# VectorE builds the next indicator ahead of the message, and two bias products become one

**Profiler page.** How to read it: one execution, slowest core, us unless ns; L and a number is a source line. 1 busy time by engine, 2 the same in 40 slices (tenths; PEclk the granted TensorE clock), 3 DMA queues, 4 the chain that set the end, 5 groups by cost and what they waited for, 6 DMA issues and landing times. The chain is left out here.

```text
span 2300.5 us, 41215 instructions
## 1 busy us (share of the span) xinstructions
PE 1925.9 (84%) x10226; PEld 1592.2 (69%) x10226; DVE 1593.9 (69%) x3624; ACT 1353.8 (59%) x2428; POOL 1464.5 (64%) x991
## 2 busy tenths in 40 slices
PE   4686899889888988898889888988897486899878
PEld 3465677767766776677677767776776365688668
DVE  6555777777767776777677767777775467899745
ACT  2333766676667666666666666667665364566423
POOL 2122887788788877887788778878887460355400
PEclk9898999999999999999999999999999796899979
DMA  8656888988898889888888898889887881000002
GB/s 293 276 227 175 155 148 147 180 155 150 143 179 149 152 144 176 157 146 147 172 155 149 144 171 159 149 142 181 152 149 123 244 285 55 1 0 0 20 19 94
DMA packets 306121, 337.28 MB, mean 147 GB/s; under 512 B 35430, under 2 KB 269399, under 8 KB 305808
## 3 DMA queue, kind: packets, MB, share of 16 engines
q0 software_dynamic: 112896, 102.81, 37.8%
q1 hardware_dynamic: 187088, 227.31, 32.2%
q10 hardware_dynamic: 5888, 4.40, 0.8%
HBM read 179.32 MB, written 155.07 MB: 145 GB/s over the span
## 5 line engine op out<-in xcount | busy, mean ns | idle before, releaser
L911 POOL DMA_INDIRECT sums<-summed,out_idx x784 | 1261.3, 1609 | 334.3 <-issue 178.8
L966 PE MATMUL bank<-wf,hidT 128*128 128x256 f32 x3136 | 791.1, 380 | 0.0
L966 PEld LDWEIGHTS bank<-wf,hidT 128*128 128x128 f32 x3136 | 541.0, 190 | 52.6
L1057 ACT ACTIVATE hidT<-bank,bf 128x512 f32<-128x512 f32 x392 | 269.4, 687 | 447.8 <-PE bank L944 446.3
L1182 DVE TENSOR_TENSOR msg<-bank,gathered 128x512 f32<-128x512 f32 x392 | 271.1, 692 | 353.7 <-PE bank L966 340.9
L954 PE MATMUL bank<-window,spread 128*128 128x256 f32 x784 | 205.5, 344 | 198.4 <-DVE spread L1146 186.2
L954 PEld LDWEIGHTS bank<-window,spread 128*128 128x128 f32 x784 | 121.9, 189 | 297.0 <-DVE spread L1146 187.5
L1151 DVE TENSOR_TENSOR msg_low<-msg,msg_high 128x512 fp32r<-128x512 f32 x392 | 271.5, 693 | 48.4 <-ACT msg_high L1076 22.5
L964 PE MATMUL bank<-gnn_bf_halves,ones 128*128 128x256 f32 x784 | 295.8, 377 | 0.0
L1083 ACT ACTIVATE gathered<-bank 128x512 f32<-128x512 f32 x392 | 232.6, 593 | 51.9 <-PE bank L954 49.3
L1076 ACT ACTIVATE msg_high<-msg 128x512 fp32r<-128x512 f32 x392 | 246.9, 630 | 20.2 <-DVE msg L1182 19.7
(11 more groups left out here) (327 smaller groups left out, 2847.5 us busy)
## 6 DMA issues: line engine op xcount, KB each, us to landing
window<-xn_halves SPq DMA_DIRECT2D x392, 128.0 KB, 3.6
sums<-gate SPq DMA_DIRECT2D x32, 800.0 KB, 10.0
src_row<-id_rows SPq DMA_DIRECT2D x98, 256.0 KB, 4.5
dst_row<-id_rows SPq DMA_DIRECT2D x196, 128.0 KB
part<-sums SPq DMA_DIRECT2D x48, 512.0 KB, 6.0
attr<-attr_T SPq DMA_DIRECT2D x588, 40.0 KB
xn_halves<-xn_halves SPq DMA_DIRECT2D x7, 1792.0 KB, 6.5
sums<-summed,out_idx POOLq DMA_INDIRECT x784
```

Source lines behind the costliest of these rows:

```text
L911: nc.gpsimd.indirect_dma_start(g.sums_dram[k], bass.IndirectOffsetOnAxis(ap=out_idx[:, ET * c + t:ET * c + t + 1], axis=0), summed[c % 2][ ...
L966: mm = T.matmul(out, hidT[:, j // 2, f, ds((2 * (j % 2) + t) * P, P)], g.wf2[:, f, :], start=False, stop=f == CB - 1)
L1057: A.activation(hidT[:, h, f, :], hps[:], ACT.Silu, bias=g.bf1[:, f:f + 1]).then_inc(hid_ready, 1)
```

**Old kernel.**

- median of 3 runs: 2307.29 us (2301.31 to 2310.48)
- profiled execution: 2302.29 us, its span 2300.5 us
- PE busy: 1925.9 us (84%)
- DVE busy: 1593.9 us (69%)
- ACT busy: 1353.8 us (59%)
- POOL busy: 1464.5 us (64%)
- mean granted TensorE clock: 0.959

**Task.**

```python
filt = silu(rbf @ Wf1 + bf1) @ Wf2 + bf2          # per edge
msg = x[col] * filt                                # col = dst, sorted
agg = segment_sum(msg, row)                        # row = src
...
return out * gate @ Wproj + bproj                  # mixing part
...
return out_x @ W_out + b_out                       # slices
```

**Change tried.** On VectorE, the indicator that is for two pairs ahead is written before the message of the present pair and no longer after it. In three places, the bias of two tiles is brought into a PSUM bank by one matmul of 512 columns, whose moving operand is the same row block read twice by a zero stride, instead of by one matmul of 256 columns for each tile.

```diff
+def for_tiles(row, n):
+
+    return row[:].unsqueeze(1).to_broadcast([BIAS_ROWS, n, C])
...
+                T.matmul(fps[j % 2][:], g.ones2[:], for_tiles(g.bf2, 2), start=True, stop=False)
                 for t in range(2):
                     out = fps[j % 2][:, ds(t * C, C)]
-                    T.matmul(out, g.ones2[:], g.bf2[:], start=True, stop=False)
                     for f in range(CB):
                         mm = T.matmul(out, hidT[:, j // 2, f, ds((2 * (j % 2) + t) * P, P)], g.wf2[:, f, :],
-                                      start=False, stop=f == CB - 1)
+                                      start=False, stop=t == 1 and f == CB - 1)
...
+                    T.matmul(bankK[:, 0:len(pair_tiles(k)) * C], g.ones2[:], for_tiles(g.bproj, len(pair_tiles(k))),
+                             start=True, stop=False)
                     for n, t in enumerate(pair_tiles(k)):
                         out = bankK[:, ds(n * C, C)]
-                        T.matmul(out, g.ones2[:], g.bproj[:], start=True, stop=False)
...
             def chunk(i, p, last, work):
                 c = 2 * i + p
                 for j in range(PAIRS):
-                    message(c, j)
                     if j < 2:
                         indicate(c, j + 2)
                     elif not last:
                         indicate(c + 1, j - 2)
+                    message(c, j)
                     if not last:
                         equal(i + p, 1 - p, j)
                     low_half(c, j)
...
-                nc.tensor.matmul(out, g.ones2[:], g.b_out[:], start=True, stop=False)
+                if u % 2 == 0:
+                    n = min(2, NT - u)
+                    nc.tensor.matmul(yps[u // 2 % 8][:, 0:n * C], g.ones2[:], for_tiles(g.b_out, n), start=True, stop=False)
```

More of the change, by code:

```diff
@@ L1034, in output @@
                     pe.wait_ge(t_free, T_PER * s + T_PER)
+                    T.matmul(bankK[:, 0:len(pair_tiles(k)) * C], g.ones2[:], for_tiles(g.bproj, len(pair_tiles(k))),
+                             start=True, stop=False)
                     for n, t in enumerate(pair_tiles(k)):
                         out = bankK[:, ds(n * C, C)]
-                        T.matmul(out, g.ones2[:], g.bproj[:], start=True, stop=False)
                         for f in range(CB):
                             mm = T.matmul(out, gate[:, f, ds(t * P, P)], g.wproj[:, f, :],
-                                          start=False, stop=f == CB - 1)
+                                          start=False, stop=t == pair_tiles(k)[-1] and f == CB - 1)
                     mm.then_inc(k_made, 1)
@@ L2036, in _ @@
                         mm = nc.tensor.matmul(out, x[u % 2][:, q, :], y[:, q, :], start=False,
-                                              stop=x is w_low and q == HGB - 1)
+                                              stop=(u % 2 == 1 or u == NT - 1) and x is w_low and q == HGB - 1)
                 mm.then_inc(multiplied, 1)
```

**After the run.** The kernel now needs 2.8% less time.

| | before | after |
|---|---|---|
| median | 2306.32 us (4 runs) | 2241.14 us (4 runs, 2239.14 to 2243.95) |
| ratio to before | | 0.9719 (95% interval 0.9696 to 0.9742) |
| span of the profiled execution | 2300.5 us | 2242.2 us |
| a pair, 300 to 1000 us (700 us over half the scatters) | 4.01 us (349) | 3.85 us (364) |
| first to last scatter | 1570.7 us | 1505.1 us |

The account below looks back on a forecast made before the run. The prediction took the message stage's loop as the pace before and GpSimd's 3.8 us a pair as the floor after: 0.23 us by 392 pairs is 90 us, so 2307 less about 84 gives 2223 us, range 2170 to 2285.

Parts of the forecast that it names:

- The loop of message, indicator, gather and filter: Message stage: VectorE's message, then indicator, TensorE's gather, then filter products, which the next message awaits; about 4.03 us a pair.
- GpSimd's issue of scatters is the floor after the swap: Message stage: GpSimd needs 1599 ns and 0.30 us of issue per scatter, 3.8 us a pair, which stops the gain.
- The gain of 0.23 us a pair, 90 us, less about 6 for waits on landing scatters: Message stage: 0.23 us by 392 pairs is 90 us, some lost again to scatter landings; 2307 less about 84.
- The loop itself could fall by 0.45 us: Message stage: without TensorE's wait for the indicator, 0.45 us a pair, the loop could reach 3.58 us.
- The idle time ahead of the message: VectorE idled 1.48 us before the message, 0.74 where less is free; this was to hold the indicator's 0.35 us.
- The way to a slower kernel: VectorE late in each second pair, indicator delaying the message 0.35 us: 69 us over 196 pairs, 2375 us; slower 0.06.
- Joined bias products: Bias matmuls, one of 512 columns for two of 256: one weight load and some 0.02 us a pair saved.
- The DMA engines, 0.88 busy: Message stage: their load may take back some of the 90 us, through a few more waits for earlier scatters to land.

**Why the prediction was right, and where a size was off.**

Forecast were 2223 us, in a range of 2170 to 2285; measured were 2241.14. The gain forecast was 84 us, the measured one 65.

In what follows, a pair is two tiles of 128 edges; the gather products are those by which TensorE multiplies a window, a block of node rows, with the indicator that VectorE writes; the message is VectorE's product of the gathered rows and of TensorE's filter products; a scatter is one indirect DMA of GpSimd, which adds the sums of a tile to a table.

The main cause of the gain is that VectorE writes the indicator of two pairs ahead before the message and no longer behind it, so that TensorE's gather products no longer wait for a message that itself waits for the filter products; and the gain ends where GpSimd puts out scatters almost without a pause, one in 1.922 us instead of 2.006. With the swap alone the kernel took 2239.17 us, 0.9702 of before; with the joined bias products alone 2306.42 us, 0.9990; and in the old order, with four indicator buffers and the indicator written three pairs ahead, 2236.79 us, 0.9690.

- *The loop of message, indicator, gather and filter paces the kernel before.* Right. TensorE's wait for the indicator between 300 and 1700 us went from 164.5 to 31.1 us (with what the profile puts down to issue, from 175.8 to 59.3), and the message's wait for the filter products from 295.6 to 43.4 us. With half of the scatters left out, the kernel before took 2292.44 us and still 4.00 us a pair, so GpSimd was not what held it, though it cost 14 us.
- *GpSimd's issue of scatters is the floor after the swap.* Right. With half of the scatters left out, the changed kernel fell from 2241.14 to 2184.92 us. With every window loaded twice, 15% more bytes in all, it took 2245.34 us. Between 300 and 1700 us GpSimd was in a scatter or its issue for 97% of the time, and after the last gather, while TensorE, VectorE and ScalarE stood still, it went on with 11 scatters in 20 us, as in the 20 us before. GpSimd's own work explains all of these. That the landing of the scatters' own transfers takes part was not tested apart; GpSimd waited for it 18.1 us in 1400.
- *The gain of 0.23 us a pair, 90 us, less about 6 for waits on landing scatters.* The mechanism held; this term was sized too large. It took 4.03 us for a pair before, where 700 us over 349 scatters, two a pair, are 4.01, and 3.80 for the floor, where its own figures (1599 ns and 33.3 us in 109) give 3.81 and the scatters of the changed kernel ran at 2 x 1.922 = 3.84. The real term is 0.084 us by 783 scatters, 65.6 us. The floor was reckoned with one mean scatter and one mean issue and nothing between; in the changed kernel a scatter with its issue is 1.91 us, and what waits remain for sums, for row numbers and for landed scatters bring it to 1.922.
- *The loop itself could fall by 0.45 us, the whole of TensorE's wait for the indicator, to 3.58.* This step was wrong, though GpSimd's floor hid it. With half of the scatters left out, the swap brought a pair from 4.00 to 3.72 us, by 0.28 and not by 0.45. A wait removed in a loop was not won in full here. What took its place is open: in those two kernels VectorE's wait for ScalarE's high half of the message rose from 17.9 to 152.6 us between 300 and 1700 us, and TensorE was 0.94 busy after the swap (659.45 of 700 us); which of the two sets the 3.72 was not isolated.
- *The idle time ahead of the message holds the indicator's 0.35 us, even where less is free.* Right for calm pairs, with 1.02 us of idle left between indicator and message in one of them. Not where the output stage, other work woven into the same loop, has a part on VectorE: in one such pair the message began 1.05 us after the filter products were done, and TensorE still waited 0.48 us for the indicator. The way to a slower kernel that the prediction named, where VectorE is late and the indicator delays the message by its 0.35 us, can thus arise in single pairs; over the stage the time fell all the same.
- *Joined bias products are worth next to nothing.* Right: ratio 0.9990 (0.9979 to 1.0002) alone. The 0.02 us a pair put on them came with no working; over 392 pairs they would be 8 us or 0.34%, more than this interval allows.
- *The DMA engines, 0.88 busy, take some of it back, about 6 us.* Hardly. The changed kernel's waits of scatters for earlier ones to land were 18.1 us in 1400, against 18.0 before. With every window loaded twice they were 30.3 us, and the time stayed within the intervals. By the Trainium skill, page "Perfetto Trace Analysis", section "Identifying the Most-Contended Engine", the busy share of 16 DMA engines misleads and the HBM's use is to be read in its place. The trace agrees: 164 GB/s at a share of 0.90 left room for 197.

Where the rest of TensorE's head start went can be read at the end of the message stage: the last gather started 84.0 us earlier, the last scatter 62.8 us earlier. The sums that TensorE had made ahead lay in their buffers while GpSimd worked off its queue; from 1700 to 1720 us TensorE, VectorE and ScalarE were not busy at all, and GpSimd was for 16.83 of the 20 us.

The mechanism of the forecast was right. Its too fast loop did the time no harm, because GpSimd's floor of 3.84 us lies above both the 3.58 us forecast for the loop and the 3.72 us measured.

**What to carry to other kernels.**

What this kernel showed can be tried in others. When an engine's in-order program holds both an item that others need early and one that itself waits long, put the one whose inputs are ready first; the trace shows the case as an idle time ahead of the first and a wait elsewhere for the second. Before adding up the gain, find the next limit: for each other engine, its busy time plus its issue gaps for one unit of work (here 1.61 + 0.31 us for a scatter), and let the gain end there. To tell an engine's issue from a shortage of transfer capacity, double other transfers and leave the issue as it is.

When two traces are compared, add the waits under "issue" and under a neighbouring instruction to those under the releaser. With the bias products joined and the old order kept, the wait for the indicator seemed to halve, from 164.5 to 87.5 us; all waits of the gather products together were 175.2 us against 175.8.

**What the runs showed of the hardware that was not expected.**

The busy share of the DMA engines grew far less than their traffic. With every window loaded twice, the message stage moved 197 GB/s instead of 164, a fifth more, while the share went from 0.90 to 0.98 and the time stayed (2245.34 against 2241.14 us, within the intervals). A share of 0.9 was no sign of a limit here.

The joined bias product, with its row block read twice by a zero stride, took 399 ns on average for 512 columns, and two of 256 columns 377 ns each, whose records overlap with those of the products behind them. It did no harm and brought no time: from the first bias product's start to the end of the last filter product of a pair it was 2.12 us before (1004.10 to 1006.22 in its trace) and 2.12 us after (1000.01 to 1002.13).
